# Groups of 1024 rows, chunks of 2048 columns, 8192-byte runs and a last chunk in four pieces

## The chip, the cores and the metric

The kernel runs on one core of one Trainium2 chip. The metric is the device time in microseconds (us) of one execution. The kernel before took 728.89 us, the median of three runs (727.39 to 729.6).

## What is computed

Dropout on `x`, a product with a dense 8192 x 8192 matrix, a residual and a layer norm over the 64 features. Everything is float32.

```python
keep = (u >= 0.1).astype(x.dtype)
x_drop = x * keep / 0.9                      # x, u: (8192, 64)
y = x + jnp.matmul(adj, x_drop)              # adj: (8192, 8192), 268 MB
m = y.mean(-1, keepdims=True); v = y.var(-1, keepdims=True)
out = (y - m) / jnp.sqrt(v + 1e-5)
```

## The kernel before

Each engine has its own program, written out by hand; semaphores join them.

**Tiles.** `adj` is read once. The rows are cut into G = 4 groups of 2048, the columns into C = 8 chunks of KC = 1024, so there are 32 chunks (group, chunk) in order. A chunk is loaded by SP in two halves `i`, each 8 rows per partition by 1024 columns: 4 MiB in runs of 4096 bytes (L154). The halves go round RING = 3 slots of `adj_in`. SP issues a load when the last transpose that reads its slot is done (`turned`).

**Transposes.** VectorE (DVE) turns each half in four quarters `q` with 32x32 block transposes into `adj_t[:, q]` (`turn`, L211), eight per chunk, in the order of `TURN_ORDER`: (0,0) (1,0) (2,0) (0,1) (3,0) (1,1) (2,1) (3,1), as (q, i). So the slot of half 0 comes free with the fifth turn, and only after half 1 has landed. `turn` of chunk n waits for `quarter_used` of chunk n-1: the products have read that quarter.

**Products.** TensorE (PE) takes quarter q when both its halves are turned: `contract` makes 32 products of 512 moving columns (L310), on four row groups and two column groups of the array. Four `acc` banks in PSUM collect them. The stationary operand is `x_rep`, `x_drop` repeated on the four row groups: `spread_step` multiplies by a selection matrix into `spread` (L302), and ScalarE (ACT) copies that to `x_rep` (L167). One spread step a chunk, between quarters 1 and 2. Each product instruction of the program is two MATMUL and two LDWEIGHTS records in the profile.

**x.** `x` and `u` come in 8 pieces of 2 x 256 KB in runs of 512 bytes (`load_x`). Piece 0 is loaded by ACT's queue, pieces 1 to 3 by GpSimd's (POOL), 4 to 7 by POOL as staging comes free. `drop` (L199) makes a piece of `x_drop`; in group 0 it stands ahead of the fourth turn, piece 0 ahead of everything.

**Row norm.** After a group ACT copies `acc` to `sums` (`copy_sums`, L178), PE folds the partial sums (L337), DVE adds the residual `h` (L218) and makes the statistics (L224), POOL takes the root and scales. For groups 0 to 2 these stand among the next group's turns: the fold after chunk 0's products, the residual in chunk 1, statistics in chunks 2 and 3.

**End.** Of the last chunk the turns of half 0 come first. `contract_last(q, 0)` makes products of 256 columns for half 0, then half the tiles are copied and folded, then come the products for half 1, the second copy (L183), the second fold (L378), statistics, root, scaling and the last store.

Of the kernel before, what the change touches and what calls it, by code (L numbers as in the profile page):

```python
# [19 lines left out]
Q = 4  # L20
# [5 lines left out]
def build(nc, x, adj, u, out):  # L26
    N, D = x.shape
    E = 2
    RE = 8
    G = 4  # L30
    ROWS = N // G
    TILES = ROWS // P
    KC = 1024
    C = N // KC
    CHUNKS = G * C
    BLOCKS = KC // (2 * B * E)
    CW = KC // (P * E)
    COLS = TILES * B
    HALVES = TILES // RE
    RING = 3  # L40
    SPAN = TILES * D
    TH = TILES // 2
# [4 lines left out]
    assert COLS == 512 and PIECE == 512 and SPAN == 2 * 512 and HALVES == 2 and TH == RE and BLOCKS == 2 * Q  # L47
# [3 lines left out]
    adj_v = adj.rearrange("(g i p e) k -> g i p e k", i=HALVES, p=P, e=RE)  # L51
# [4 lines left out]

    x_v = x.rearrange("(w p e) d -> p w (e d)", p=P, e=RE)
    out_v = out.rearrange("(w p e) d -> p w (e d)", p=P, e=RE)

    with ExitStack() as ctx:  # L60
# [9 lines left out]
        adj_in = sb("adj_in", [P, RING, RE, KC])  # L70
        adj_t = sb("adj_t", [P, Q, BLOCKS * COLS])
        x_drop = sb("x_drop", [P, C, PIECE])
        x_rep = sb("x_rep", [P, 2, Q, PIECE])
# [3 lines left out]

        last_half = x_drop[:, 0:2, :].rearrange("p i f -> p (i f)")
        x_in = sums[:, :].rearrange("p (i f) -> p i f", f=PIECE)
# [11 lines left out]
        x_loaded = [sem(f"x_loaded{i}") for i in range(C)]  # L91
# [6 lines left out]
        sums_copied = sem("sums_copied")  # L98
        agg_ready = sem("agg_ready")
# [8 lines left out]
        last_used = sem("last_used")  # L108
        last_sums = sem("last_sums")
        last_agg = sem("last_agg")  # L110
        last_h = sem("last_h")
        last_stats = sem("last_stats")
        last_aggregated = sem("last_aggregated")
        last_var = sem("last_var")
        last_rstd = sem("last_rstd")
        last_centred = [sem(f"last_centred{i}") for i in range(2)]
        last_rows = [sem(f"last_rows{i}") for i in range(2)]
        last_stored = [sem(f"last_stored{i}") for i in range(2)]
# [5 lines left out]

        def turns(n, q, i):

            if n == LC:
                return n * TURNS + i * Q + q + 1
            return n * TURNS + TURN_ORDER.index((q, i)) + 1

        def tiles_h(b):
            return h[:, b * 512:(b + 1) * 512].rearrange("p (n d) -> p n d", d=D)

        def store_last(eng, b):
            eng.wait_ge(last_rows[b], 1)
            eng.dma_start(out_v[:, (G - 1) * HALVES + b, :], h[:, b * 512:(b + 1) * 512]).then_inc(last_stored[b], 16)
            eng.wait_ge(last_stored[b], 16)
# [7 lines left out]
        @block.sync  # L145
        def _(sp):
            for g in range(G):
                for c in range(C):
                    for i in range(HALVES):
                        n = (g * C + c) * HALVES + i  # L150
                        if n >= RING:
                            m, half = divmod(n - RING, HALVES)
                            sp.wait_ge(turned, turns(m, Q - 1, half))
                        sp.dma_start(adj_in[:, n % RING, :, :], adj_v[g, i, :, :, c * KC:(c + 1) * KC]).then_inc(adj_loaded[n % RING], 16)  # L154
            store_last(sp, 1)

        @block.scalar
        def _(act):
            load_x(act, 0)

            def copy_spread(s):

                act.wait_ge(spread_ready, s + 1)
                if s >= 2:
                    act.wait_ge(quarter_used, (s - 1) * Q)
                for q in range(Q):
                    nc.scalar.activation(x_rep[:, s % 2, q, :], spread[q][:, :], COPY).then_inc(spread_copied, 1)  # L167

            def copy_sums(g):
                if g == G - 1:  # L170
                    act.wait_ge(last_used, Q)
                else:
                    act.wait_ge(quarter_used, (g + 1) * C * Q)
                if g > 0:
                    act.wait_ge(agg_ready, 2 * g)
                for q in range(Q):
                    dst = sums[:, :].rearrange("f (n q r) -> f q n r", q=Q, r=B)[:, q]
                    nc.scalar.activation(dst, acc[q][:, :].rearrange("f (n r) -> f n r", r=B), COPY).then_inc(sums_copied, 1)  # L178

            def copy_last_sums():  # L180
                act.wait_ge(last_used, 2 * Q)
                for q in range(Q):
                    nc.scalar.activation(last_half[:, :].rearrange("f (n q r) -> f q n r", q=Q, r=B)[:, q],  # L183
                                         acc[q][:, :].rearrange("f (n r) -> f n r", r=B)[:, TH:TILES], COPY).then_inc(last_sums, 1)

            copy_spread(0)
            for g in range(G):
                for c in range(C):
                    if g * C + c + 1 < CHUNKS:
                        copy_spread(g * C + c + 1)  # L190
                copy_sums(g)
            copy_last_sums()
            store_last(act, 0)

        @block.vector
        def _(dve):
# [5 lines left out]
            def turn(n, q, i):  # L202

                m = n * HALVES + i
                slot = m % RING
                dve.wait_ge(adj_loaded[slot], (m // RING + 1) * 16)
                if n > 0:
                    dve.wait_ge(quarter_used, (n - 1) * Q + q + 1)  # L208
                src = adj_in[:, slot, :, :].rearrange("p n (a k s e) -> p a e n k s", k=BLOCKS, s=B, e=E)
                dst = adj_t[:, q, :].rearrange("p (k i n r) -> p i n k r", k=BLOCKS, i=HALVES, n=TH, r=B)  # L210
                nc.vector.transpose(dst[:, i], src[:, q // E, q % E]).then_inc(turned, 1)  # L211

            def add_residual(g):
                dve.wait_ge(h_loaded, (g + 1) * 16)
                for b in range(2):
                    dve.wait_ge(agg_ready, 2 * g + b + 1)
                    part = h[:, b * 512:(b + 1) * 512]
                    nc.vector.scalar_tensor_tensor(out=part, in0=agg[b][:, :], scalar=1.0 / (1.0 - P_DROP), in1=part,  # L218
                                                   op0=ALU.mult, op1=ALU.add).then_inc(h_ready, 1)

            def row_stats(g, b):
                dve.wait_ge(h_ready, 2 * g + b + 1)
                for n in range(b * TH, (b + 1) * TH):
                    nc.vector.bn_stats(out=stats[:, n, :], in_=h[:, n * D:(n + 1) * D]).then_inc(stats_ready, 1)  # L224

            def aggregate_stats(g):
                dve.wait_ge(stats_ready, (g + 1) * TILES)
                for n in range(TILES):
                    nc.vector.bn_aggr(out=mean_var[:, n, :], in_=stats[:, n, :]).then_inc(stats_aggregated, 1)

            def add_eps(g):
                dve.wait_ge(stats_aggregated, (g + 1) * TILES)
                nc.vector.tensor_scalar(var_eps[:, :], mean_var[:, :, 1], EPS, None, ALU.add).then_inc(var_ready, 1)  # L233

            def chunk(g, c):
                n = g * C + c
                for turn_no, (q, i) in enumerate(TURN_ORDER):
                    if turn_no == 3:
                        if g == 0 and c + 1 < C:
                            drop(c + 1)  # L240
                        if g > 0 and c in (2, 3):
                            row_stats(g - 1, c - 2)
                        if g > 0 and c == 4:
                            aggregate_stats(g - 1)
                        if g > 0 and c == 5:
                            add_eps(g - 1)
                    if turn_no == 5 and g > 0 and c == 1:
                        add_residual(g - 1)
                    turn(n, q, i)

            def last_rows_part(b):
                tiles = range(b * TH, (b + 1) * TH)
                for k in range(b + 1):
                    dve.wait_ge(last_agg, b + k + 1)
                    size = TH // (b + 1)
                    cols = slice((b * TH + k * size) * D, (b * TH + (k + 1) * size) * D)
                    nc.vector.scalar_tensor_tensor(out=h[:, cols], in0=spread[b + k + b][:, 0:size * D], scalar=1.0 / (1.0 - P_DROP),  # L257
                                                   in1=h[:, cols], op0=ALU.mult, op1=ALU.add).then_inc(last_h, 1)
                for k in range(b + 1):
                    dve.wait_ge(last_h, b + k + 1)  # L260
                    size = TH // (b + 1)
                    for n in range(b * TH + k * size, b * TH + (k + 1) * size):
                        nc.vector.bn_stats(out=stats[:, n, :], in_=h[:, n * D:(n + 1) * D]).then_inc(last_stats, 1)  # L263
                dve.wait_ge(last_stats, (b + 1) * TH)
                for n in tiles:
                    nc.vector.bn_aggr(out=mean_var[:, n, :], in_=stats[:, n, :]).then_inc(last_aggregated, 1)  # L266
                dve.wait_ge(last_aggregated, (b + 1) * TH)
# [193 lines left out]
```

## Time and profile before

| | |
|---|---|
| median of three runs | 728.89 us |
| the profiled execution | 727.52 us |
| its span, first to last instruction | 725.7 us |
| DVE busy | 593.2 us (82%) |
| PE busy | 558.8 us (77%) |
| DMA in the chain that ended last | 69% |
| mean granted TensorE clock | 0.911 of 2.4 GHz |

The time is the span and about 1.8 us around it. The chain is what released each step, back from the last instruction; a DMA in it means that an engine waited for a landing. Times in rows are us from the span's start.

### The profile page before, as it was taken

The page shows a single profiled execution, that of the slowest core. Times are in us where ns is not written, and L with a number is a line of the kernel's source. Part 1 is how long each engine was busy: PE and PEld are TensorE (multiplying, and loading weights), DVE is VectorE, ACT ScalarE, POOL GpSimd, SP SyncE. Part 2 cuts the span into 40 slices and gives each one's busy share as a digit, 9 for nine tenths or more (in the row PEclk, how much of TensorE's full clock was granted, in tenths as well). Part 3 has the DMA queues.
Part 4 walks back from the last instruction along what each step waited for, and adds up shares of the span by engine and source line. Part 5 has one row for each costly group of instructions (what it writes and reads, how often), then busy time and mean ns, then how long its engine had stood idle before and what let it go on. Part 6 is the DMA issues. An engine that isn't in the chain of part 4 may idle for free.

```text
span 725.7 us, 18744 instructions
## 1 busy us (share of the span) xinstructions
PE 558.8 (77%) x8848; PEld 220.2 (30%) x8848; DVE 593.2 (82%) x408; ACT 76.9 (11%) x149; POOL 44.9 (6%) x50
## 2 busy tenths in 40 slices
PE   1087768898788888886879897785888988778884
PEld 0032222333234333322324232232333433222373
DVE  0688778899888998987878999886889899887972
ACT  1011001111020111110121111011121100111110
POOL 5000100000000000040000000040000000030002
PEclk9998989989899999998999999897998999999887
DMA  9999999999999999999999999999999999999900
GB/s 327 380 408 397 394 409 408 407 408 408 406 405 401 408 400 408 405 403 407 407 410 402 406 402 407 406 383 411 408 408 405 403 406 401 403 410 399 405 21 31
DMA packets 70108, 278.02 MB, mean 383 GB/s; under 512 B 1424, under 2 KB 2448, under 8 KB 70032
## 3 DMA queue, kind: packets, MB, share of 16 engines
q1 hardware_dynamic: 66704, 268.70, 93.3%
q0 software_dynamic: 2128, 7.34, 2.9%
q8 instruction: 69, 1.13, 0.6%
q10 hardware_dynamic: 1200, 0.79, 0.4%
q14 instruction: 7, 0.06, 0.0%
HBM read 274.73 MB, written 2.10 MB: 381 GB/s over the span
## 4 chain that ended last, share of the span: by engine, by line
DMA 69%; DVE 11%; issue 9%; PE 9%; POOL 1%; ACT 0%; POOLq 0%; DVEq 0%; SPq 0%
DMA adj_in<-adj 69%; DVE adj_t L211 10%; PE acc L310 8%; PE spread L337 1%; PE spread L302 0%; ACT sums L178 0%; POOLq L60 0%; POOL rstd L407 0%; DVEq L208 0%; DVE stats L263 0%; POOL h L440 0%; POOL h L436 0%; DVE h L257 0%; DVE h L286 0%; DVE mean_var L266 0%
## 5 line engine op out<-in xcount | busy, mean ns | idle before, releaser
L211 DVE STREAM_TRANSPOSE adj_t<-adj_in 128x2048 f32<-128x2048 f32 x256 | 569.4, 2281 | 101.4 <-DMA adj_in<-adj 84.3
L310 PE MATMUL acc<-adj_t,x_rep 32*64 32x512 f32 (+1 forms) x8448 | 506.7, 628 | 140.6 <-DVE adj_t L211 140.6
L310 PEld LDWEIGHTS acc<-adj_t,x_rep 32*64 32x64 f32 x8448 | 191.3, 144 | 450.6 <-issue 264.9
L167 ACT ACTIVATE x_rep<-spread 128x512 f32<-128x512 f32 x128 | 66.1, 603 | 595.6 <-PE spread L302 595.6
L302 PE MATMUL spread<-x_drop,sel 32*128 32x512 f32 x256 | 37.4, 655 | 15.0 <-DVE x_drop L199 15.0
L390 POOL TENSOR_TENSOR rstd<-var_eps,neg_half 128x16 f32<-128x16 f32 x3 | 8.8, 2932 | 534.2 <-DVE var_eps L233 534.2
L302 PEld LDWEIGHTS spread<-x_drop,sel 32*128 32x128 f32 x256 | 10.2, 186 | 40.1 <-issue 25.2
L199 DVE SCALAR_TENSOR_TENSOR x_drop<-x_drop,sums 128x512 f32<-128x512 f32 x8 | 5.2, 655 | 14.2 <-DMA x_drop<-u 14.2
L337 PE MATMUL spread<-fold,sums 128*128 128x64 f32 x112 | 14.0, 284 | 2.2 <-ACT sums L178 2.2
L337 PEld LDWEIGHTS spread<-fold,sums 128*128 128x128 f32 x112 | 13.4, 199 | 5.1 <-ACT sums L178 2.6
L257 DVE SCALAR_TENSOR_TENSOR h<-spread,h 128x256 f32<-128x256 f32 (+1 forms) x3 | 1.5, 514 | 12.6 <-PE spread L378 11.7
L178 ACT ACTIVATE sums<-acc 128x512 f32<-128x512 f32 x16 | 8.3, 602 | 27.4 <-PE acc L310 27.4
L140 POOL DMA_DIRECT2D sums<-x x7 | 5.5, 780 | 61.8 <-DVE x_drop L199 61.1
L407 POOL TENSOR_TENSOR rstd<-var_eps,neg_half 128x8 f32<-128x8 f32 x2 | 3.7, 1836 | 53.6 <-DVE var_eps L268 53.6
L224 DVE BATCH_NORM_STATS2 stats<-h 128x6 f32<-128x64 f32 x48 | 6.4, 211 | 0.0
L396 POOL TENSOR_TENSOR h<-h,rstd 128x1024 f32<-128x1024 f32 x3 | 5.7, 1904 | 0.4
L392 POOL TENSOR_TENSOR h<-h,mean_var 128x1024 f32<-128x1024 f32 x3 | 5.7, 1904 | 0.0
L141 POOL DMA_DIRECT2D x_drop<-u x7 | 5.2, 750 | 0.0
L385 POOL DMA_DIRECT2D h<-x x4 | 2.9, 724 | 24.3 <-DMA out<-h 24.3
L218 DVE SCALAR_TENSOR_TENSOR h<-spread,h 128x512 f32<-128x512 f32 x6 | 3.8, 664 | 0.0
L370 PE MATMUL spread<-fold,sums 128*128 128x64 f32 x16 | 3.6, 421 | 0.0
L370 PEld LDWEIGHTS spread<-fold,sums 128*128 128x128 f32 x16 | 3.5, 333 | 0.0
(24 smaller groups left out, 23.2 us busy)
## 6 DMA issues: line engine op xcount, KB each, us to landing
adj_in<-adj SPq DMA_DIRECT2D x64, 4096.0 KB, 18.9
h<-x POOLq DMA_DIRECT2D x4, 512.0 KB, 8.2
sums<-x POOLq DMA_DIRECT2D x7, 256.0 KB, 7.1
x_drop<-u POOLq DMA_DIRECT2D x7, 256.0 KB, 7.9
out<-h POOLq DMA_DIRECT2D x3, 512.0 KB, 8.6
sums<-x ACTq DMA_DIRECT2D x1, 256.0 KB, 2.7
x_drop<-u ACTq DMA_DIRECT2D x1, 256.0 KB, 13.0
out<-h ACTq DMA_DIRECT2D x1, 256.0 KB, 2.1
```

What stands on the lines that cost most here:

```text
L140: eng.dma_start(x_in[:, i % STAGES, :].rearrange("p (w f) -> p w f", w=CW), x_k[i]).then_inc(x_loaded[i], 16)
L167: nc.scalar.activation(x_rep[:, s % 2, q, :], spread[q][:, :], COPY).then_inc(spread_copied, 1)
L178: nc.scalar.activation(dst, acc[q][:, :].rearrange("f (n r) -> f n r", r=B), COPY).then_inc(sums_copied, 1)
L211: nc.vector.transpose(dst[:, i], src[:, q // E, q % E]).then_inc(turned, 1)
L224: nc.vector.bn_stats(out=stats[:, n, :], in_=h[:, n * D:(n + 1) * D]).then_inc(stats_ready, 1)
L302: last = nc.tensor.matmul(spread[q][:, :], sel[part, :], x_drop[part, s % C, :], start=True, stop=True)
L310: return nc.tensor.matmul(acc[r][half * D:(half + 1) * D, cols], x_rep[part, (g * C + c) % 2, kq, col:col + D], adj_t[part, q, k * COLS:(k ...
L337: last = nc.tensor.matmul(dst[:, k * D:(k + 1) * D], src[:, n * P:(n + 1) * P], fold[:, :], start=start, stop=stop)
L370: nc.tensor.matmul(spread[2 + b][:, k * D:(k + 1) * D], sums[:, n * P:(n + 1) * P], fold[:, :], start=(k == 0), stop=False)
L390: nc.gpsimd.tensor_tensor(rstd[:, :], var_eps[:, :], neg_half[:, :], ALU.pow).then_inc(rstd_ready, 1)
L392: nc.gpsimd.tensor_tensor(h_rows, h_rows, mean_var[:, :, 0:1].broadcast_to([P, TILES, D]), ALU.subtract).then_inc(centred, 1)
L396: nc.gpsimd.tensor_tensor(h_rows, h_rows, rstd[:, :].rearrange("p (n d) -> p n d", d=1).broadcast_to([P, TILES, D]), ALU.mult).then_inc(ro ...
```

## The change

Groups have 1024 rows (G = 8, 8 tiles of 128) and chunks 2048 columns (C = 4). There are again 32 chunks of 8 MiB and 62 loads of 4 MiB ahead of the last chunk, but a half is now 4 rows per partition by 2048 columns, in runs of 8192 bytes. `acc` holds 256 columns a bank, and a quarter has 64 products of 256 moving columns. A chunk uses two pieces of `x`, so it has two spread steps, after quarter 1 and after quarter 3. The fold of the group before stands between quarters 0 and 1 of chunk 0, its residual after the seventh turn of chunk 0, its statistics in chunk 1. The last chunk comes in four pieces: columns 0 to 1023 as two halves of rows, then twice 512 columns of all rows, in runs of 4096 and 2048 bytes; its products run once, followed by one copy (shared by ACT and DVE), one fold and one epilogue in two halves.

```diff
@@ sizes
-    RE = 8
-    G = 4
+    G = 8
+    HALVES = 2
+    RH = TILES // HALVES
-    KC = 1024
+    KC = 2048
-    BLOCKS = KC // (2 * B * E)
-    CW = KC // (P * E)
+    STEPS = 2
+    KS = KC // STEPS
+    BLOCKS = KS // (B * E)
+    CW = KS // (P * E)
-    adj_v = adj.rearrange("(g i p e) k -> g i p e k", i=HALVES, p=P, e=RE)
+    adj_v = adj.rearrange("(g p n) k -> g p n k", p=P, n=TILES)
-        adj_in = sb("adj_in", [P, RING, RE, KC])
+        adj_in = sb("adj_in", [P, RING * RH, KC])
@@ sync
-                        sp.dma_start(adj_in[:, n % RING, :, :], adj_v[g, i, :, :, c * KC:(c + 1) * KC]).then_inc(adj_loaded[n % RING], 16)
+                        sp.dma_start(adj_in[:, slot_rows(m), :],
+                                     adj_v[g, :, i * RH:(i + 1) * RH, c * KC:(c + 1) * KC]).then_inc(adj_loaded[slot(m)], 16)
+            for i in range(HALVES):
+                m = LC * HALVES + i
+                wait_free(m)
+                sp.dma_start(adj_in[:, slot_rows(m), 0:KS],
+                             adj_v[G - 1, :, i * RH:(i + 1) * RH, k:k + KS]).then_inc(last_loaded[i], 16)
+            for i in range(2):
+                cols = slice(KS + i * HC, KS + (i + 1) * HC)
+                sp.dma_start(adj_in[:, rows, cols], adj_v[G - 1, :, :, k + KS + i * HC:k + KS + (i + 1) * HC]).then_inc(last_loaded[2 + i], 16)
@@ scalar
             load_x(act, 0)
+            load_x(act, 1)
@@ vector, chunk()
                     if turn_no == 3:
-                        if g == 0 and c + 1 < C:
-                            drop(c + 1)
+                        for s in range(STEPS):
+                            if n + 1 < C:
+                                drop((n + 1) * STEPS + s)
+                        if g > 0 and c == 1:
+                            row_stats(g - 1, 0)
+                            row_stats(g - 1, 1)
                     turn(n, q, i)
+                    if turn_no == 6 and g > 0 and c == 0:
+                        add_residual(g - 1, 0)
+                        add_residual(g - 1, 1)
...
             drop(0)
+            drop(1)
@@ tensor
                     contract(g, c, 0)
+                    if g > 0 and c == 0:
+                        pe.wait_ge(sums_copied, g * Q)
+                        fold_group(0)
+                        fold_group(1)
                     contract(g, c, 1)
-                    if g > 0 and c == 1:
+                    if g > 0 and c == 0:
                         pe.wait_ge(h_ready, 2 * g)
-                    spread_step(n + 1)
+                    spread_step((n + 1) * STEPS)
                     contract(g, c, 2)
                     contract(g, c, 3)
-                    if g > 0 and c == 0:
-                        fold_group(g - 1)
+                    spread_step((n + 1) * STEPS + 1)
-            for q in range(Q):
-                contract_last(q, 0)
...
+            contract(G - 1, C - 1, 0)
+            contract(G - 1, C - 1, 1)
+            contract_last(2)
+            contract_last(3)
+            pe.wait_ge(sums_copied, (G - 1) * Q + 2)
+            pe.wait_ge(sums_added, 2)
+            fold_group(0)
+            fold_group(1)
@@ gpsimd
-            for i in range(1, STAGES):
+            for i in range(2, STAGES):
                 load_x(pool, i)
```

**The start.** ACT's first rows in the program before (`x_drop<-u` is the load of a piece of `u`):

```order
L140 DMA sums<-x 128x4x128
L141 DMA x_drop<-u 128x4x128
L167 ACT_TABLE_LOAD
L167 ACTIVATE x_rep<-spread 128x512 x36
L178 ACTIVATE sums<-acc 128x16x32 x4
```

and after the change:

```order
L141 DMA x_in<-x 128x4x128
L142 DMA x_drop<-u 128x4x128
L141 DMA x_in<-x 128x4x128
L142 DMA x_drop<-u 128x4x128
L185 ACT_TABLE_LOAD
L185 ACTIVATE x_rep<-spread 128x512 x40
```

Piece 1 moved from POOL's queue to ACT's. DVE's first rows before, with what they wait for (`x_loaded1` tells that piece 1 has landed):

```order
L199 SCALAR_TENSOR_TENSOR x_drop<-x_drop,sums 128x512 [waits x_loaded0]
L211 STREAM_TRANSPOSE adj_t<-adj_in 128x8x8x32 [waits adj_loaded0] x3
L199 SCALAR_TENSOR_TENSOR x_drop<-x_drop,sums 128x512 [waits x_loaded1]
L211 STREAM_TRANSPOSE adj_t<-adj_in 128x8x8x32 [waits adj_loaded1]
L211 STREAM_TRANSPOSE adj_t<-adj_in 128x8x8x32 [waits adj_loaded0]
```

and after:

```order
L216 SCALAR_TENSOR_TENSOR x_drop<-x_drop,x_in 128x512 [waits x_loaded0]
L216 SCALAR_TENSOR_TENSOR x_drop<-x_drop,x_in 128x512 [waits x_loaded1]
L230 STREAM_TRANSPOSE adj_t<-adj_in 128x4x16x32 [waits adj_loaded1] x3
L216 SCALAR_TENSOR_TENSOR x_drop<-x_drop,x_in 128x512 [waits x_loaded2]
L216 SCALAR_TENSOR_TENSOR x_drop<-x_drop,x_in 128x512 [waits x_loaded3]
L230 STREAM_TRANSPOSE adj_t<-adj_in 128x4x16x32 [waits adj_loaded2]
L230 STREAM_TRANSPOSE adj_t<-adj_in 128x4x16x32 [waits adj_loaded1]
```

The wait for piece 1 moved from after the third turn to ahead of the first.

**A group's boundary.** PE's rows at the first chunk of group 1 before (x128 are two quarters, `fold` is the fold):

```order
L302 MATMUL spread<-x_drop,sel 128x512 x4
L310 MATMUL acc<-adj_t,x_rep 64x512 x64
L337 MATMUL spread<-fold,sums 128x64 x16
L310 MATMUL acc<-adj_t,x_rep 64x512 x64
L302 MATMUL spread<-x_drop,sel 128x512 x4
```

and after:

```order
L326 MATMUL spread<-x_drop,sel 128x512 x4
L334 MATMUL acc<-adj_t,x_rep 64x256 x64
L366 MATMUL spread<-fold,sums 128x64 x8
L334 MATMUL acc<-adj_t,x_rep 64x256 x64
L326 MATMUL spread<-x_drop,sel 128x512 x4
L334 MATMUL acc<-adj_t,x_rep 64x256 x128
```

The x64 before the fold was the last two quarters of chunk 0 and is now its first quarter alone, so the fold is needed earlier; a spread step now also stands right ahead of the group's first product.

## Rows read from the trace of the kernel before

**Rows 1.** The page: busy time, share of the span, records; GB/s in 40 slices.
```profile
PE 558.8 (77%) x8848; PEld 220.2 (30%) x8848; DVE 593.2 (82%) x408; ACT 76.9 (11%) x149; POOL 44.9 (6%) x50
...
GB/s 327 380 408 397 394 409 408 407 408 408 406 405 401 408 400 408 405 403 407 407 410 402 406 402 407 406 383 411 408 408 405 403 406 401 403 410 399 405 21 31
```

**Rows 2.** The chain in order of time: start us, us, what (from issue to landing).
```profile
36.90 18.78 DMA adj_in<-adj
...
82.66 19.04 DMA adj_in<-adj
...
126.76 17.18 DMA adj_in<-adj
...
189.58 15.88 DMA adj_in<-adj
...
210.02 17.10 DMA adj_in<-adj
...
231.67 15.97 DMA adj_in<-adj
...
610.90 16.94 DMA adj_in<-adj
...
653.15 18.31 DMA adj_in<-adj
```

**Rows 3.** DMA queues from 24 to 31 us: packets, MB, share of 16 engines.
```profile
q1 hardware_dynamic: 697, 2.85, 102.1%
```

**Rows 4.** DMA queues from 5 to 9 us; q1 is SP's, q10 is ACT's.
```profile
q1 hardware_dynamic: 342, 1.40, 87.2%
q10 hardware_dynamic: 334, 0.17, 14.2%
```

**Rows 5.** DMA queues from 714 to 718 us: ACT's last store, 128 packets of 2048 bytes.
```profile
q10 hardware_dynamic: 144, 0.26, 17.4%
```

**Rows 6.** DMA queues over the whole span, from the page.
```profile
q8 instruction: 69, 1.13, 0.6%
```

**Rows 7.** Timeline, start: start us, us, engine, line, operation, count [idle before].
```profile
14.24 0.69 DVE L199 SCALAR_TENSOR_TENSOR x_drop<-x_drop,sums 128x512 f32<-128x512 f32 x1 [14.24 <-DMA x_drop<-u]
...
20.14 6.70 DVE L211 STREAM_TRANSPOSE adj_t<-adj_in 128x2048 f32<-128x2048 f32 x3 [5.21 <-DMA adj_in<-adj]
26.76 0.65 DVE L199 SCALAR_TENSOR_TENSOR x_drop<-x_drop,sums 128x512 f32<-128x512 f32 x1
```

**Rows 8.** Timeline around the end of group 0: PE and ACT.
```profile
187.41 9.91 PE L310 MATMUL acc<-adj_t,x_rep 32*64 32x512 f32 x128 [4.24 <-DVE adj_t L211]
...
198.32 7.12 PE L310 MATMUL acc<-adj_t,x_rep 32*64 32x512 f32 x128
...
205.55 2.06 ACT L178 ACTIVATE sums<-acc 128x512 f32<-128x512 f32 x4 [5.03 <-PE acc L310]
```

**Rows 9.** Timeline, the end.
```profile
671.48 15.47 DVE L211 STREAM_TRANSPOSE adj_t<-adj_in 128x2048 f32<-128x2048 f32 x7 [4.79 <-DMA adj_in<-adj]
...
673.85 9.04 PE L310 MATMUL acc<-adj_t,x_rep 32*64 32x512 f32 x128 [6.21 <-DVE adj_t L211]
...
683.89 14.42 PE L310 MATMUL acc<-adj_t,x_rep 32*64 32x512 f32 x384
...
706.45 8.14 PE L310 MATMUL acc<-adj_t,x_rep 32*64 32x256 f32 x256
...
708.21 5.92 PEld L310 LDWEIGHTS acc<-adj_t,x_rep 32*64 32x64 f32 x216 [0.15 <-issue]
...
714.72 0.38 ACT L183 ACTIVATE x_drop<-acc 128x256 f32<-128x256 f32 x1 [14.28 <-PE acc L310]
...
715.98 2.00 PE L378 MATMUL spread<-fold,x_drop 128*128 128x64 f32 x16 [1.39 <-ACT x_drop L183]
717.12 0.42 DVE L257 SCALAR_TENSOR_TENSOR h<-spread,h 128x256 f32<-128x256 f32 x1 [11.19 <-PE spread L378]
...
720.42 2.01 POOL L407 TENSOR_TENSOR rstd<-var_eps,neg_half 128x8 f32<-128x8 f32 x1 [10.17 <-DVE var_eps L268]
722.54 0.69 DVE L286 TENSOR_TENSOR h<-h,rstd 128x512 f32<-128x512 f32 x1 [1.60 <-POOL rstd L407]
```

**Rows 10.** Groups by line: busy us, mean ns of one, idle before, releaser.
```profile
L211 DVE STREAM_TRANSPOSE adj_t<-adj_in 128x2048 f32<-128x2048 f32 x256 | 569.4, 2281 | 101.4 <-DMA adj_in<-adj 84.3 <-PE acc L310 17.0
...
L167 ACT ACTIVATE x_rep<-spread 128x512 f32<-128x512 f32 x128 | 66.1, 603 | 595.6 <-PE spread L302 595.6
L302 PE MATMUL spread<-x_drop,sel 32*128 32x512 f32 x256 | 37.4, 655 | 15.0 <-DVE x_drop L199 15.0
...
L183 ACT ACTIVATE x_drop<-acc 128x256 f32<-128x256 f32 x4 | 1.2, 388 | 14.3 <-PE acc L310 14.3
```

More of the change, by code:

```diff
@@ L107, in build @@
         out_stored = sem("out_stored")
[L108 to L118, printed above, removed]
+        last_stored = [sem(f"last_stored{i}") for i in range(HALVES)]
         const_step = sem("const_step")
@@ L249, in chunk @@
-                    turn(n, q, i)
[L251 to L267, printed above, removed]
-                nc.vector.tensor_scalar(var_eps[:, b * TH:(b + 1) * TH], mean_var[:, b * TH:(b + 1) * TH, 1], EPS, None,
-                                        ALU.add).then_inc(last_var, 1)
@@ L271, in _ @@
+                    if turn_no == 6 and g > 0 and c == 1:
+                        for b in range(HALVES):
+                            aggregate_stats(g - 1, b)
+                        for b in range(HALVES):
+                            add_eps(g - 1, b)
             drop(0)
+            drop(1)
             for g in range(G):
@@ L335, in fold_tiles, with contract_last @@
-            def fold_tiles(dst, src, tiles, start=True, stop=True):
-                for k, n in enumerate(tiles):
-                    last = nc.tensor.matmul(dst[:, k * D:(k + 1) * D], src[:, n * P:(n + 1) * P], fold[:, :], start=start, stop=stop)
-                return last
-            def fold_group(g):
-                pe.wait_ge(const_ready, 3)
-                pe.wait_ge(sums_copied, (g + 1) * Q)
-                pe.wait_ge(spread_copied, ((g + 1) * C + 2) * Q)
-                for b in range(2):
-                    fold_tiles(agg[b], sums, range(b * TH, (b + 1) * TH)).then_inc(agg_ready, 1)
+            def contract_last(q):
+                if q == 2:
+                    pe.wait_ge(spread_copied, CHUNKS * STEPS * Q)
+                for e in range(E):
+                    pe.wait_ge(turned, turns(LC, q, e))
+                    for k in range(HB):
+                        for r in range(Q):
+                            j = e * HB + k
+                            last = product(STEPS - 1, (q - 2) * HB + k, e, r, adj_t[:, q, j * COLS:(j + 1) * COLS],
+                                           False, q == Q - 1 and j >= BLOCKS - 2)
+                last.then_inc(quarter_used, 1)
@@ L347, in _, with fold_group @@
+            def fold_group(b):
+                for k in range(RH):
+                    n = b * RH + k
+                    last = nc.tensor.matmul(agg[b][:, k * D:(k + 1) * D], sums[:, n * P:(n + 1) * P], fold[:, :], start=True, stop=True)
+                last.then_inc(agg_ready, 1)
             spread_step(0)
+            spread_step(1)
             for g in range(G):
```

257 lines of the change are left out of this document (123 added, 134 removed).

## The prediction, as it went on record

> **What bounds the kernel now.** I read the chain of waits first. Where it ran in the steady part, each step is a load of `adj`: between 101.70 (82.66 + 19.04) and 671.46 us (653.15 + 18.31) 27 chunks landed, 21.10 us a chunk [rows 2]. The queues say the same: from 24 to 31 us SP's queue alone keeps all 16 engines full, at 7 x 16 / 697 = 160.7 ns for a packet of 4096 bytes [rows 3], and the page shows some 400 GB/s in all slices but the last two and the first ones [rows 1]. A load is 1024 packets, 64 an engine, so 10.28 us. DVE is second, with 8 transposes of 2281 ns or 18.2 us a chunk [rows 10]; PE third, with 9.91 + 1.14 + 7.12, some 18 us a chunk with part of it at the lower clock [rows 8]. The kernel has three stretches: to the landing of load 7 (counted from 0) at 101.70 us, the steady part to the landing of load 61 at 671.46 us, and the end, 725.7 - 671.5 = 54.2 us [rows 1, 2]. I sum the change over these.
>
> **1. Runs of 8192 bytes.** The trace has no such packet, so I extrapolate. A packet takes, by share times window over count: 512 bytes 14.2% x 64 us / 334 = 27.2 ns [rows 4], 2048 bytes 17.4% x 64 / 128 = 87 ns [rows 5], 4096 bytes 102.1% x 112 / 697 = 164 ns [rows 3]. The line through the first and the last has 7.6 ns that don't depend on size; the line through the last two has 10. One packet of 8192 then takes 320 or 318 ns where two of 4096 take 328. Ends: nothing saved (were the fixed part paid for each 4096 bytes), and 10 ns in 328. I take 7.6 ns: 2.4%, 0.25 us a load. For the 54 loads of the steady part: -13.4 us (0 to -17).
>
> The Trainium skill (DMA: Bandwidth & Descriptors, "Bandwidth") says that from HBM to SBUF the HBM side binds, at about 358 GB/s a core. By that rule longer runs would bring nothing; the trace already moves 408 GB/s, above it, so the measurement decides against it here.
>
> **2. Twice the PE instructions.** Products of half the columns are twice as many: 8512 matmul instructions instead of 4424, with two MATMUL and two LDWEIGHTS records each, so 34,048 records where the page has 8848 + 8848 = 17,696 [rows 1]. The instruction queue fetched 69 packets of 16 KB (1.13 MB) [rows 6], 256 records a packet; it will fetch 64 more. What does one cost? A usual chunk lands 20.5 us after the last (227.12 to 247.64), but seven of the 27, from the one at 143.94 to that at 627.84, took 21.5 to 21.7, as 205.46 to 227.12 [rows 2]. That is 1.15 us about every 80 us, in which some eight packets came. I read it as: each packet holds one DMA engine for about a us (0.6% x 16 x 725.7 / 69 = 1.01), in turn over eight engines, and a load ends with its slowest engine. So 0.15 us a packet. 56 of the new packets fall into the steady part: +8.4 us. Bounds: +3.5 (a us spread over all 16 engines) and +9. The skill (Runtime: NRT & Kernel Launch, "Instruction fetch mechanics") has the same block, 16 KiB or 256 instructions, and calls the crossing mostly hidden; were it hidden for DMA too, this term would be zero and the result 8 us lower.
>
> **3. PE's work itself** costs nothing: 216 records of 256 columns were issued in 5.92 us, 27.4 ns each, against 7.12 / 128 = 55.6 ns for 512 columns [rows 8, 9]. 512 x 27.4 = 14.0 us a chunk, as before at the higher clock. The second spread step adds 1.14 us on PE and 4 x 0.60 on ACT [rows 8, 10]; both lie in PE's wait for the next chunk (4.24 us in [rows 8]). Without that cover it would be 31 x 1.1 = 34 us.
>
> **4. Group boundaries**, seven instead of three. ACT copies the sums after the last quarter, and now also after the second spread step: 1.14 + 4 x 0.60 + 4 x 0.39 = 5.1 us behind that quarter [rows 8, 10]. The last quarter ended at 198.32 + 7.12 = 205.4, some 20 us after the landing 2.4 us ahead of 187.41 [rows 8]; the next product could start at 20.5 + 2.3 = 22.8, so it waits 1 to 2.5 us. The fold comes a quarter later, and DVE's eighth turn waits for it and the residual, up to 4 us. What is late next: the slot of half 0, which comes free 4.6 us after a landing, while the load in flight needs 10 more and an issue about 2 (estimated from the last store: 2.4 us from the end of the multiply to the end of the span for 0.7 us of data). So 3.6 us of lateness are free. I take +1.5 in all; bounds 0 and +6.
>
> **5. The start.** This is the change's hidden price. From 5 to 9 us SP's queue and ACT's got 342 and 334 packets: the engines take them in turn, one for one, whatever their size [rows 4]. So 512 bytes on ACT's queue wait for 4096 of SP's. `u` of piece 0, 32 packets an engine, was so delayed to 14.2 us [rows 7]. Now ACT's queue holds after 5 us 3 x 32 packets an engine (`u` of piece 0 and piece 1) and each waits for a packet of 8192: 313 + 27 = 340 ns. SP has 96 packets an engine in its three loads, some 88 of them left at 5 us. 88 x 0.34 = 29.9, POOL's 16 packets an engine add about 4.2, then ACT's last 8 run free: piece 1 lands at 39.5 us. DVE waits for it ahead of the first transpose, which used to start at 20.14 [rows 7]. From there: drop 0.7, three turns 6.9, two drops 1.3, two turns 4.6 give 53.0; only then is a slot free, and SP's queue has been empty since 39. Load 3 lands at 53.0 + 2 + 10 = 65 us, where it landed at 36.90 + 18.78 = 55.68 [rows 2]. Part is paid back, since pieces 5 to 7 are loaded in the gap. Loads 4 to 7 at 10.0 to 10.2 us each and one fetch delay give 107.0 for load 7, against 101.70: +5.3 us, the savings of parts 1 and 2 included. Bounds: -3 (piece 1 arrives in time) and +9.
>
> **6. The end.** Before, from load 61: chunk 30's products end at 683.89 + 7.12 = 691.0, 19.5 us after it; then products for half 0, a copy, a fold, products for half 1 until 714.6 (43.1), and 11.1 us of copy, fold, norm and store [rows 9]. Now PE goes on: spread step 1.1, then 4 quarters x 128 records x 27.4 ns = 14.0, so 34.6 us after load 61. DVE isn't later: seven turns ended at 15.5 [rows 9], the six left end at 29. Nor is the DMA: the second piece waits for a slot until 4.6 + 2, then three pieces take 5.2 + 5.6 + 5.6, so the last lands at 23 and its turn comes at 24.3. The rest: copies of 256 columns on two engines, 2 each, 0.9; fold of the first half 1.1; DVE's two halves 1.5 each; root of 4 columns about 1.3 (8 took 2.01); multiply 0.4; store 2.4, about 9.8 us in place of 11.1. End at 44.4 instead of 54.2: -9.8 us (-6 to -12).
>
> **Sum.** +5.3 - 13.4 + 8.4 + 1.5 - 9.8 = -8.0 us. The profiled execution took 727.52 us, 1.4 below the median; I take the difference from the median: 720.9 us, rounded to 720.5.
>
> **Rivals.**
> *Piece 1 comes early* (11%): the queues share by bytes, or DMA deals out 8192 in smaller parts, though at the better rate. Then the start costs nothing or gains: -8.0 - 8 = -16, 712 us. Against it: the one-for-one row.
> *Runs don't become long packets* (12%): the packets stay 4096 bytes. No gain in part 1, but at 188 ns a round piece 1 lands at 27 us and the first slot is free at 40, so no gap at the start either: 0 + 8.4 + 1.5 + 1 - 9.8 = +1, 730 us. The rule on HBM above would lead here too, its rate being the same for any run.
> *Long packets, same rate* (9%), the slower side: 8192 bytes take 322 ns, but ACT's small packets still wait for them. The start costs +7, the steady part +9.9, the end -9.8: +7, 736 us. It decides if the fixed part saved is under 3 ns a packet.
> *DVE or PE becomes the bound at the boundaries* (6%): if a boundary is later than the free 3.6 us by 2 to 3 us, seven of them cost +14 to +20, and the time is 732 us or more.
> *The forecast's own case* (62%): 715 to 727, the bounds of parts 4 and 5 and half of those of 1 and 2. The equal-time band is 0.3%, 2.2 us, about what a measurement of this kernel can tell: 726.7 to 731.1. Faster: 61 of the 62, the 11, and a little of the rest: 0.73. Same: 0.13. Slower: 0.14. The range, with the early piece and the long-run failures in, is 710 to 733.
>
> **What would show it.** In the profile after: SP's queue with half the packets (about 34,000) and a chunk landing each 20.0 us between fetch delays; 133 instruction packets, a delay of 1.1 us every second chunk or so; the first transpose at about 40 us and a DMA gap of some 14 us around 45; no wait for landings that grows at the boundaries; the end 44 us after load 61. I am wrong if packets of 8192 bytes take 328 ns or more, if `x` lands before 30 us, or if DVE waits long for PE.

## The result and the profile after

The changed kernel took 849.5 us (four runs, 847.8 to 861.5) against 728.1: a ratio of 1.166 (1.162 to 1.169). The run of 861.5 us fell in a slower state of the chip; the ratio leaves it out, and the median of the other three, with which the experiments are compared, is 848.4. The forecast was 720.5, with 733 as the upper end. The sign was wrong, and the size too: some 120 us slower.

The page of the kernel after: busy times, GB/s in 40 slices, three of the queues, and the chain by engine and line, which answer to [rows 1] and [rows 6].

```profile
PE 637.3 (75%) x17024; PEld 461.5 (54%) x17024; DVE 598.3 (70%) x430; ACT 141.9 (17%) x287; POOL 51.8 (6%) x73
...
GB/s 346 371 216 334 376 362 392 374 264 353 300 411 317 397 331 353 337 262 401 361 395 378 261 386 300 313 367 344 351 307 305 328 328 417 282 395 281 278 263 15
...
q1 hardware_dynamic: 36016, 268.57, 77.7%
...
q8 instruction: 133, 2.18, 1.0%
...
PE 73%; issue 17%; DMA 5%; DVE 3%; ACT 2%; ACTq 0%; POOLq 0%; POOL 0%; DVEq 0%
PE acc L334 62%; PE spread L326 9%; DMA x_drop<-u 5%; DVE adj_t L230 3%; PE spread L366 2%; ACT x_rep L185 1%; DVE stats L250 0%; ACT sums L195 0%; DVE x_drop L216 0%; POOLq L64 0%; POOL rstd L407 0%; ACTq L141 0%; DVE sums L298 0%; ACTq L1
```

Of the kernel before, the chain by engine, and the row of its products (busy, mean ns of one, idle before, releaser):

```profile
DMA 69%; DVE 11%; issue 9%; PE 9%; POOL 1%; ACT 0%; POOLq 0%; DVEq 0%; SPq 0%
...
L310 PE MATMUL acc<-adj_t,x_rep 32*64 32x512 f32 (+1 forms) x8448 | 506.7, 628 | 140.6 <-DVE adj_t L211 140.6
```

The chain has gone from the loads to PE: 73% PE and 17% "issue" (time in which an engine waited for nothing that the profile shows), where the chain before was 69% DMA and 9% issue. The queues are no longer full. SP's queue holds 36,016 packets instead of 66,704 (about 34,000 forecast), and there are 133 instruction packets, as forecast. The waits say who holds whom (engine, line, waited for: us in total, times, longest):

```profile
DVE adj_t L230 <- PE acc L334: 157.4, 64, 6.0
PE acc L334 <- issue: 133.5, 82, 3.3
...
PE acc L334 <- ACT sums L195: 17.9, 7, 2.6
...
PE acc L334 <- DVE adj_t L230: 8.3, 3, 7.9
```

DVE waits 157 us for PE, and there is no row any more in which it waits for a landing of `adj`. PE waits hardly at all for DVE (8.3 us, before 140.6), but 133.5 us for "issue", 82 times and up to 3.3 us, where the kernel before has no such wait: nothing in the program held it. SP, in turn, waits for DVE's transposes, so the loads start late. The timeline of PE (start us, us, operation, count, idle before) in the middle of the kernel:

```profile
303.52 4.05 PE L334 MATMUL acc<-adj_t,x_rep 32*64 32x256 f32 x135
...
309.47 0.42 PE L334 MATMUL acc<-adj_t,x_rep 32*64 32x256 f32 x1 [1.89 <-issue]
...
309.82 1.14 PE L326 MATMUL spread<-x_drop,sel 32*128 32x512 f32 x8
...
310.89 8.80 PE L334 MATMUL acc<-adj_t,x_rep 32*64 32x256 f32 x246
...
321.95 0.67 PE L334 MATMUL acc<-adj_t,x_rep 32*64 32x256 f32 x10 [2.26 <-issue]
...
332.25 1.07 PE L334 MATMUL acc<-adj_t,x_rep 32*64 32x256 f32 x18 [1.65 <-issue]
```

The pauses of 1.89, 2.26 and 1.65 us fall inside a quarter, where no semaphore stands. What is regular is the count: the three come after 11,166, 11,676 and 12,188 MATMUL and LDWEIGHTS records, 510 and 512 apart, and an instruction packet (a block, below) holds 256. Over the whole run 66 pauses for issue are longer than 1 us, and in each PE went on 2.2 to 2.6 us after an instruction packet had begun to move. So PE waits for its own instructions. From 400 to 500 us the queues held (packets, MB, share):

```profile
q1 hardware_dynamic: 4280, 33.95, 83.1%
...
q8 instruction: 17, 0.28, 1.1%
```

17 blocks in 100 us, 5.9 us a block; over the whole run the median from one block to the next is 6.1 us. Of the 132 steps from block to block, 60 lie where SP's queue kept the engines over 95% busy: their median is 6.2 us, and none is under 4.3. In 17 it kept them under 20% busy, and the median is 3.6. PE uses up a block, 128 MATMUL and 128 LDWEIGHTS records, in 128 x 27.4 ns = 3.5 us. A chunk has 1,056 records, 4.12 blocks, so 4.12 x 6.1 = 25.1 us, while its loads need 20. That is the new period: load 7 landed at 116.0 us and load 61 at 793.0, 27 chunks at 25.1 us, where it was 21.1 before. So of the 123 us by which the span grew, this stretch has 107, the start 14, and the end 2, where it should have gained 10: PE was behind when the last loads came. The end of the kernel after, where no load is in flight:

```profile
825.35 14.07 PE L334 MATMUL acc<-adj_t,x_rep 32*64 32x256 f32 x512
...
839.53 0.76 DVE L298 COPY sums<-acc 128x256 f32<-128x256 f32 x2 [10.48 <-PE acc L334]
839.59 0.66 ACT L209 ACTIVATE sums<-acc 128x256 f32<-128x256 f32 x2 [12.03 <-PE acc L334]
...
840.43 1.97 PE L366 MATMUL spread<-fold,sums 128*128 128x64 f32 x16 [1.01 <-DVE sums L298]
...
843.39 1.03 POOL L407 TENSOR_TENSOR rstd<-var_eps,neg_half 128x4 f32<-128x4 f32 x1 [46.95 <-DVE var_eps L260]
...
846.18 0.42 DVE L311 TENSOR_TENSOR h<-h,rstd 128x256 f32<-128x256 f32 x1 [0.18 <-POOL rstd L407]
```

512 MATMUL records in 14.07 us, 27.5 ns each, with their weight loads four blocks of instructions, and no pause.

### The profile page after: what moved, and what is told of

Its sections match the earlier page's. It is cut to its first block, busy times and chain, and to the rows that moved or that the text cites. A ratio compares the mean times of both kernels' runs of the same rounds, so it can differ in the third digit from the quotient of the medians.

```text
span 848.8 us, 35368 instructions
## 1 busy us (share of the span) xinstructions
PE 637.3 (75%) x17024; PEld 461.5 (54%) x17024; DVE 598.3 (70%) x430; ACT 141.9 (17%) x287; POOL 51.8 (6%) x73
## 3 DMA queue, kind: packets, MB, share of 16 engines
q1 hardware_dynamic: 36016, 268.57, 77.7%
## 4 chain that ended last, share of the span: by engine, by line
PE 73%; issue 17%; DMA 5%; DVE 3%; ACT 2%; ACTq 0%; POOLq 0%; POOL 0%; DVEq 0%
PE acc L334 62%; PE spread L326 9%; DMA x_drop<-u 5%; DVE adj_t L230 3%; PE spread L366 2%; ACT x_rep L185 1%; DVE stats L250 0%; ACT sums L195 0%; DVE x_drop L216 0%; POOLq L64 0%; POOL rstd L407 0%; ACTq L141 0%; DVE sums L298 0%; ACTq L142 0%; DVE h L244 0%
## 5 line engine op out<-in xcount | busy, mean ns | idle before, releaser
L230 DVE STREAM_TRANSPOSE adj_t<-adj_in 128x2048 f32<-128x2048 f32 x252 | 563.3, 2285 | 157.4 <-PE acc L334 157.4
L334 PE MATMUL acc<-adj_t,x_rep 32*64 32x256 f32 x16384 | 547.6, 401 | 159.8 <-issue 133.5
L334 PEld LDWEIGHTS acc<-adj_t,x_rep 32*64 32x64 f32 x16384 | 424.5, 140 | 304.4 <-issue 228.2
L185 ACT ACTIVATE x_rep<-spread 128x512 f32<-128x512 f32 x256 | 132.2, 602 | 672.6 <-PE spread L326 672.6
L326 PE MATMUL spread<-x_drop,sel 32*128 32x512 f32 x512 | 82.7, 718 | 43.0 <-DVE x_drop L216 40.8
L326 PEld LDWEIGHTS spread<-x_drop,sel 32*128 32x128 f32 x512 | 22.0, 202 | 70.9 <-DVE x_drop L216 42.4
L407 POOL TENSOR_TENSOR rstd<-var_eps,neg_half 128x4 f32<-128x4 f32 x16 | 16.3, 1026 | 700.2 <-DVE var_eps L260 700.2
L244 DVE SCALAR_TENSOR_TENSOR h<-spread,h 128x256 f32<-128x256 f32 x16 | 6.8, 424 | 38.1 <-PE spread L366 38.1
L195 ACT ACTIVATE sums<-acc 128x256 f32<-128x256 f32 x28 | 8.7, 434 | 0.0
L417 POOL TENSOR_TENSOR h<-h,rstd 128x512 f32<-128x512 f32 x7 | 7.3, 1044 | 1.0
L413 POOL TENSOR_TENSOR h<-h,mean_var 128x512 f32<-128x512 f32 x7 | 7.3, 1040 | 0.0
```

What stands on the lines that cost most here:

```text
L185: nc.scalar.activation(x_rep[:, s % STEPS, q, :], spread[q][:, :], COPY).then_inc(spread_copied, 1)
L195: nc.scalar.activation(sums_of(q), acc[q][:, 0:COLS].rearrange("f (n r) -> f n r", r=B), COPY).then_inc(sums_copied, 1)
L244: nc.vector.scalar_tensor_tensor(out=halves_h(b), in0=agg[b][:, 0:RH * D], scalar=1.0 / (1.0 - P_DROP), in1=halves_h(b), op0=ALU.mult, op1 ...
L326: last = nc.tensor.matmul(spread[q][:, :], sel[part, :], x_drop[part, s % PIECES, :], start=True, stop=True)
L334: return nc.tensor.matmul(acc[r][half * D:(half + 1) * D, 0:COLS], x_rep[part, step, kq, col:col + D], moving[part], start=start, stop=stop)
L407: nc.gpsimd.tensor_tensor(rstd[:, tiles], var_eps[:, tiles], neg_half[:, tiles], ALU.pow).then_inc(rstd_ready, 1)
```

## The experiments

**Theory A**: PE is starved of instructions. A block takes some 6 us to come while loads keep the DMA engines busy, and MATMULs of 256 columns use it up in 3.5. **Rivals**: B, the array, the weight loads (LDWEIGHTS were busy 54% of the time) or the second spread step bound PE; C, the long runs, or the fold and copies at the boundaries, leave the gaps. A2 is a variant of A: it is the packets of 8192 bytes that hold the block up. The clock is no rival: PE was granted 0.939 of 2.4 GHz in the kernel after, against 0.911 before.

### Half the products, each twice as wide

```diff
-                for k in range(BLOCKS):
+                for k in range(HB):
...
-                        last = product(q // E, k, q % E, r, adj_t[:, q, k * COLS:(k + 1) * COLS],
+                        last = product(q // E, k, q % E, r, adj_t[:, q, k * 2 * COLS:(k + 1) * 2 * COLS],
```

> The changed kernel with half of its products left out; each of those left streams 512 moving columns instead of 256 (the output is not the reference's, since the products use the wrong half of the stationary blocks). The array streams as many columns as in the changed kernel, but PE has half the product instructions. Theory A (PE is starved of instructions: a block of 256 records takes about 6.2 us to fetch while loads are in flight, and products of 256 columns use one up in 3.5 us): PE no longer waits for 'issue', a load lands about every 10 us again, and the span falls from 849 to about 720 to 730 us. Theory B (the array, the weight loads or the two spread steps bound PE): PE does the same column work, so at least 820 us. Theory C (runs of 8192 bytes or the fold and ACT's waits at the boundaries leave gaps): also 800 us or more, since none of that is touched.

Measured: 718.4 us, ratio 0.986 (0.983 to 0.990). Below, this is the wide kernel. The page's chain by engine and line:

```profile
PE 41%; DMA 37%; DVE 12%; issue 8%; ACT 2%; ACTq 0%; POOLq 0%; POOL 0%; DVEq 0%
PE acc L334 35%; DMA adj_in<-adj 31%; DVE adj_t L230 10%; DMA x_drop<-u 6%; PE spread L326 4%; PE spread L366 2%; ACT x_rep L185 2%; DVE stats L250 1%; DVE x_drop L216 0%; ACT sums L195 0%; POOLq L64 0%; POOL rstd L407 0%; ACTq L141 0%; DVE
```

Its waits (engine, line, waited for: us, times, longest):

```profile
DVE adj_t L230 <- DMA adj_in<-adj: 39.6, 22, 3.9
...
DVE adj_t L230 <- PE acc L334: 19.4, 19, 1.8
```

The same tiles, loads, boundaries and columns through the array; half the instructions; 130 us less. PE has no wait for issue left (the 8% of issue in its chain are about the 9% of the kernel before), and DVE waits for landings again. C falls, and of B the column work and the second spread step. But half the products also load half the weights, so this run can't tell the weight loads from the instructions; the kernel with hardly any load traffic, further down, keeps them all.

### The kernel before with each product in two

```diff
+                        for s in range(2):
+                            last = product(g, c, q, k, r, slice(s * COLS // 2, (s + 1) * COLS // 2), ..., s == 0, ..., s == 1)
```

> The kernel before with each product of 512 columns issued as two of 256: same tiles, same loads in runs of 4096 bytes, same order, twice the product instructions. Theory A, with a fetch time that does not depend on the size of the load packets (6.2 us a block): a chunk needs 4.06 blocks, 25 us in place of 21, so 728 + 31 x 4.3, about 860 us. Theory A2, with a fetch that waits behind a fixed number of load packets in an engine's queue, so that it takes half as long behind packets of 4096 bytes: 3.5 to 4 us a block, hardly a stall, about 735 us. Theory C (the cause is in the longer runs or the new order): 728 to 737 us and PE without waits for issue.

Measured: 816.5 us, ratio 1.121 (1.118 to 1.124). The waits of this kernel:

```profile
DVE adj_t L211 <- PE acc L310: 166.2, 74, 6.1
PE acc L310 <- issue: 102.5, 74, 2.5
```

So the split alone, in the old tiling with runs of 4096 bytes, costs 88 us. The median from block to block is 6.2 us: behind packets of half the size it is not shorter, which speaks against A2. It is less than the 860 expected: from load 7 to load 61 a chunk took 24.1 us, not 25, as the blocks that come in the DMA's lulls come faster (19 of 130 in 3.4 to 3.8 us).

### The changed kernel with runs of 4096 bytes

```diff
+                        for s in range(2):
+                            sp.dma_start(adj_in[:, slot_rows(m), s * KS:(s + 1) * KS], ...)
```

> The changed kernel with each 4 MiB load issued as two transfers of 1024 columns, so runs of 4096 bytes; all else as changed. Theory A with a fetch time that does not depend on the packets: 849 us or some us more. Theory A2 (the fetch waits behind load packets): blocks come in about half the time, the stalls go, and the time is 730 to 745 us. The landing of piece 1 of x should come from about 42 to about 27 us in either case.

Measured: 848.5 us (changed kernel: 848.4). 6.1 us a block again. A2 is out, and the longer runs are neither the cause nor, while PE is starved, worth anything. Piece 1 of `x` came at 33.3 us, not at 27.

### Hardly any load traffic

```diff
+                        W = KC if m < RING else 128
```

> The changed kernel in which each load after the first three brings only 128 of its 2048 columns (the rest of a slot keeps old data, so the output is not the reference's). PE, DVE and ACT do all of their work with all instructions. Theory A as it now stands (a block of instructions takes 6.1 us while loads keep the DMA engines busy, and is ready in time when they are idle): blocks come every 3.6 us where PE runs, no waits for issue, and DVE's transposes bound the kernel at 18.3 to 19.5 us a chunk: 640 to 680 us. If a block takes 6 us whatever the traffic: 4.1 x 6.1 = 25 us a chunk and about 830 us.

Measured: 686.5 us. Below, this is the light kernel. The same 133 instruction packets; the wait for issue:

```profile
PE acc L335 <- DVE adj_t L231: 39.9, 43, 7.9
...
PE acc L335 <- issue: 7.0, 4, 2.5
```

7.0 us instead of 133.5, with every product, weight load and spread step of the changed kernel. The blocks come as PE needs them, and what was left of B falls. The time is a little above the 680 expected, though a chunk took 19.4 us from load 7 to load 61, within the forecast: the rest is in the start and the end. With half the data per load:

```diff
+                        W = KC if m < RING else KS
```

> The changed kernel in which each load after the first three brings 1024 of its 2048 columns (runs of 4096 bytes, half the data; the rest of a slot keeps old data, so the output is not the reference's). The engines are busy about half the time. If a block is slow only while a load is in flight, about half the blocks take 6 us and PE waits for issue a third to a half as long as in the changed kernel (45 to 70 of 133 us): 730 to 770 us. If it is the rate of the loads that matters, and half the rate leaves room: no waits, 690 us.

Measured: 771.7 us (one run), 74.3 us of waits for issue in 46 pauses, just over half of 133.5; both are just above the ranges expected. SP's queue was busy 49.7% of the time, in the changed kernel 77.7%. Half the load traffic leaves half of the waits, as when a block is slow only while a load is in flight.

### Copies within SBUF in place of the loads

```diff
+                            sp.wait_ge(x_dropped, PIECES)
+                            for s in range(2):
+                                sp.dma_start(adj_in[...], x_drop[:, :, :].rearrange("p (a b) f -> p a (b f)", a=2))
```

> The changed kernel whose loads of groups 1 to 7 (but for the last chunk) are copies of the same size and run length from another place in SBUF, so the adjacency matrix isn't read there and the output is not the reference's. The DMA engines stay as busy, HBM is idle. It asks where the 6.1 us of a block of instructions under load come from. If the block's fetch waits in the DMA engines (their queues, the writes), blocks still take about 6 us and the kernel about 850 us, PE waiting for issue some 130 us. If it waits for HBM behind the loads' reads, blocks come in 3.6 to 4.3 us and the waits for issue nearly vanish: about 700 to 720 us, unless the copies themselves are slower than 10 us.

Measured: 1002.9 us (one run), where 850 or 700 to 720 was expected, and 214 us of waits for issue. From 400 to 500 us its queues held:

```profile
q1 hardware_dynamic: 1766, 25.56, 80.0%
...
q8 instruction: 13, 0.21, 0.8%
```

13 blocks in 100 us, 7.7 us each, with `adj` not read at all. So the block doesn't need the reads of `adj` from HBM to be slow. What holds it back in the DMA engines or on the paths around them is not shown. The copies turned out in packets of about 16 KB (25.56 MB in 1766), not 8192 bytes, and slower: 320 GB/s while the queue was busy, against 409 in the changed kernel's window. So this isn't the changed kernel's traffic exactly; 7.7 against 5.9 us may come from that.

### One and a half times the instructions

```diff
+                        for s in range(2 - r % 2):
+                            w = 2 * COLS // (2 - r % 2)
```

> The wide kernel with every other product split into two of 256 columns: 1.5 times the product instructions, some 3.1 blocks a chunk, 101 fetches in all, the same columns (output as in the wide kernel). At 6.1 us a block that is 19 us a chunk, just under the 20.6 us that a chunk's loads take. Theory A: few and short waits for issue, 718 to 728 us; of that the prediction's price of 0.15 us of load time for each of 32 fetches more is 5 us, so 723. If PE's use comes in bursts that one block ahead doesn't cover, some us more, up to 740. If the stall grew with the count of instructions alone (130 us for 64 blocks more): 784.

Measured: 732.4 us, ratio to the kernel before 1.006 (1.005 to 1.008), 14.0 us more than the wide kernel. PE waits 4.9 us for issue: the supply just holds. Of the 12.0 us by which the span grew, 8.2 lie between load 7 and load 61, with 26 of the 31 more fetches in it: 0.3 us each at most. How much of that is their price for the loads is not shown, as DVE's waits for PE grew too (at L230 from 19.4 to 26.5 us, at L244 from 12.7 to 17.3), while its waits for landings did not (from 39.6 to 37.2).

### The start

```diff
-            load_x(act, 1)
...
+                        if n == 0:
+                            drop(1)
...
-            for i in range(2, STAGES):
+            for i in range(1, STAGES):
```

> The changed kernel with piece 1 of x on POOL's queue again and its drop after the third transpose, as piece 1 had in the kernel before. It touches only the start. If the prediction's price for the start holds, load 3 lands at about 57 us instead of 70.5, and as the rest is bound by PE the whole moves by that: 849 to about 836 us. If the start costs nothing to the end (the rest catches up): 849.

Measured: 844.4 us, 4.0 less than the changed kernel instead of 13. Load 3 landed at 59.3 us, 11 earlier, but bound by PE, more than half of it is lost again. The same edit on the wide kernel:

> The wide kernel (half of the products left out, the others of 512 columns, 718.4 us) with piece 1 of x on POOL's queue again and its drop after the third transpose. Here the loads bound the steady part, so this prices the start in the regime that the prediction spoke of. The prediction's part 5 (the first slot comes free about 13 us late, part of it paid back since pieces 5 to 7 are loaded in the gap): load 3 lands 11 us earlier, load 7 some 5 to 8 us earlier, and the time is 711 to 714 us. If the start's lateness is hidden: 718.

Measured: 707.7 us, 10.7 less than the wide kernel's 718.4, and ratio 0.972 (0.970 to 0.973) to the kernel before. More than expected: load 3 landed 8.9 us earlier, load 7 8.7. Here the loads bound the steady part, and it shows what the longer runs and the new end are worth with half of the product instructions: 20 us.

### The end alone, on the kernel before

```diff
+        LAST_ORDER = ((0, 0), (1, 0), (0, 1), (1, 1), (2, 0), (3, 0), (2, 1), (3, 1))
...
+                for a in range(2):
+                    k = N - KC + a * KC // 2
+                    sp.dma_start(adj_in[:, n % RING, :, a * KC // 2:(a + 1) * KC // 2],
+                                 adj_v[G - 1, i, :, :, k:k + KC // 2]).then_inc(last_loaded[2 * a + i], 16)
```

> The kernel before with the change's end alone: the last chunk in four pieces (halves of rows by 512 columns), its products once and of 512 columns, one copy shared by ACT and DVE, one fold, the norm in two halves on DVE. By the prediction's working for the end: PE is done 34.8 us after load 61; then with 16 tiles 1.4 copy, 1.2 fold, 2 x 2.65 statistics, 2 x 1.4 scaling, 2.4 store, about 13.2 us, so 48 us in place of 54.2 and 722 us. If the single long epilogue eats what the products save: 728.

Measured: 722.4 us, ratio 0.9925 (0.991 to 0.994). It has the lowest time of those that compute the whole. Its end (start us, us):

```profile
684.39 13.99 PE L317 MATMUL acc<-adj_t,x_rep 32*64 32x512 f32 x256
...
699.69 7.13 PE L317 MATMUL acc<-adj_t,x_rep 32*64 32x512 f32 x128 [1.31 <-DVE adj_t L216]
...
706.92 1.29 DVE L283 COPY sums<-acc 128x512 f32<-128x512 f32 x2 [5.09 <-PE acc L317]
...
708.36 3.76 PE L344 MATMUL spread<-fold,sums 128*128 128x64 f32 x32 [1.54 <-DVE sums L283]
...
717.97 0.69 DVE L293 TENSOR_TENSOR h<-h,rstd 128x512 f32<-128x512 f32 x1 [0.27 <-POOL rstd L398]
```

The products of the last chunk run on from those of chunk 30 with one pause of 1.3 us, for the last turns; 14.3 us from their end to the span's end, forecast 13.2. From load 61 it took 48.8 us, forecast 48.

## Why the prediction was wrong

**What bounds the kernel now** was right for the kernel before. The three stretches of the forecast, in us of the span, with their ends at the landings of loads 7 and 61:

| | to load 7 | load 7 to 61 | end | span |
|---|---|---|---|---|
| kernel before | 101.7 | 569.8 | 54.2 | 725.7 |
| forecast | 107.0 | 566.3 | 44.4 | 717.7 |
| kernel after | 116.0 | 676.9 | 55.8 | 848.8 |
| wide kernel | 110.8 | 563.0 | 43.6 | 717.5 |
| wide kernel, early start | 102.1 | 562.8 | 43.1 | 708.0 |

The wide kernel's landings of loads 7 and 61 stand in its chain (start us, us to the landing):

```profile
95.54 15.29 DMA adj_in<-adj
...
658.97 14.91 DMA adj_in<-adj
```

**Part 3, PE's own work**, is the step that failed. It took 27.4 ns a record from the last chunk [rows 9], and that number is true: 14.07 us for 512 MATMULs in the end of the kernel after. But it was measured where no load was in flight, and carried into the stretch where all 16 engines are full. What it left out is that PE needs its instructions from those engines too. The forecast allowed for the fetch in one direction only, **part 2**: what it costs the loads. The other direction, what the loads cost the fetch, is the 130 us between this kernel and the wide one. The count was right (133 packets), the need could have been worked out (a block in 3.5 us), and the trace before has no block sooner than 6.8 us after another beside a load (three come in 3.7 to 3.8 at its end, without loads), so it could not show that 3.5 was possible. That should have been an unknown with bounds, and a rival; the slower rivals I had named were others. The sentence of the Trainium skill (Runtime: NRT & Kernel Launch, "Instruction fetch mechanics") that a block's crossing is mostly hidden holds in the kernel before and in the light kernel, and does not hold here: 133.5 us of it were visible.

**Part 2's** own price stays open. The kernel with 1.5 times the instructions was 14.0 us slower for 31 packets, where 4.7 were forecast, but part of that is PE's lateness; the price is 0.3 us a packet at most, and the forecast's 0.15 is neither confirmed nor refuted.

**Part 1** was right in kind and a little low. The queue of loads from 300 to 310 us of the wide kernel with the early start (packets, MB, share; 16 of the packets, under 512 bytes, are completions):

```profile
q1 hardware_dynamic: 531, 4.22, 101.1%
```

515 packets of 8192 bytes in 10 us on 16 engines are 311 ns each, where two of 4096 bytes take 321 [rows 3]: 3.3% instead of 2.4. The wide kernel's undisturbed chunks landed every 19.8 us, where 20.5 was usual before. But from load 7 to load 61 it gained 6.7 us, not the 18 or so that this gives and not the 11.9 of the forecast without the new fetches. So some 11 us of delays came in that the forecast had at 1.5 for the boundaries; what they are the runs do not separate. These packets moved 4.22 MB in the 10 us, 422 GB/s. The Trainium skill (DMA: Bandwidth & Descriptors, "Bandwidth") says that from HBM to SBUF the HBM side binds, at about 358 GB/s; the trace passes that here too.

**Part 4**: PE waited 17.9 us in seven times for the sums, 2.6 each, just above the forecast's 1 to 2.5. DVE waited for the fold up to 6.2 us (38.1 us in 15 times), where up to 4 was forecast; in the wide kernel, where PE is not late, it was up to 2.3.

**Part 5** was right in place, too low in price. The timeline of the start of the kernel after, DVE alone (start us, us, operation, idle before):

```profile
29.32 0.69 DVE L216 SCALAR_TENSOR_TENSOR x_drop<-x_drop,x_in 128x512 f32<-128x512 f32 x1 [29.32 <-DMA x_drop<-u]
...
42.13 0.69 DVE L216 SCALAR_TENSOR_TENSOR x_drop<-x_drop,x_in 128x512 f32<-128x512 f32 x1 [12.11 <-DMA x_drop<-u]
42.74 6.69 DVE L230 STREAM_TRANSPOSE adj_t<-adj_in 128x2048 f32<-128x2048 f32 x3
```

Piece 1 came at 42.1 us (forecast 39.5), and the first transpose at 42.7. What was priced too low besides is a load that is issued to an empty queue, as 22 of the 59 from load 3 on are in the kernel after (section 6 of its page, for all; KB each, median us from issue to landing):

```profile
adj_in<-adj SPq DMA_DIRECT2D x62, 4096.0 KB, 13.7
```

The 22 took 13.5 us, of which the packets take 9.9 (512 packets of 8192 bytes on 16 engines, 32 x 311 ns): 3.6 beyond them, where the forecast had 2. Load 3 itself took 15.5 and landed at 70.5 us, not 65. Load 7 came 9.1 us later than before in the wide kernel, where 5.3 was forecast, and 14.3 in the kernel after, where PE was short of instructions already. The edit of the start gave 10.7 us back in the wide kernel.

**Part 6** was right where PE keeps up: 43.6 us from load 61 in the wide kernel (forecast 44.4), and the end alone on the kernel before gave 722.4 where 722 was expected. In the kernel after the end took 55.8 us, since PE was behind; from the last product's end at 839.4 to 848.8 us it took 9.4 (forecast 9.8).

Without the new fetches the forecast's sum is -8.0 - 8.4 = -16.4 us; the span of the wide kernel had -8.2. It lost 5.2 of the difference between loads 7 and 61 and 3.8 at the start, and gained 0.8 at the end. So its 718.4 us, near the 720.5 that were forecast, are no proof of the sum: it has none of the 64 new fetches that were priced at 8.4 us, and two other terms were too low by about as much.

## What to carry to other kernels

Count the instructions in blocks of 16 KB beside the time in which an engine uses one up: halving the tile of a product doubles the instruction traffic at the same work. A rate of PE that was read where the DMA engines are idle need not hold beside loads. Where the loads bound the kernel, a small transfer on another queue waits for one large packet each time (`u` of piece 0 landed at 29.3 us, and at 14.2 before), so what the first steps need should be small in number of packets, or go first.

## What the runs showed of the hardware

Beside full load traffic PE got a block of 256 instruction records every 5.9 to 6.2 us (packets of 4096 and of 8192 bytes alike), which is 24 ns a record, or 48 ns for a MATMUL with its LDWEIGHTS; 7.7 us beside copies within SBUF; and every 3.5 us, as fast as it used them, at the end of the kernel, without traffic. After each of the 66 pauses over 1 us it went on 2.2 to 2.6 us after a block's packet began. At 3.1 blocks a chunk of 21 us the supply held, with 4.9 us of waits.
